# Weights loaded later, pair maxima moved by one transfer, and two groups' operands loaded in pieces

### Which function is being tuned?

```python
# x, ctx: (32, 128, 128) float32; 16 heads of 8
x = x + xattn(layernorm(x), ctx)
#   q, k, v = queries @ Wq + bq, ctx @ Wk + bk, ctx @ Wv + bv, split into heads
#   idx = top_k(norm(q), 64); q, k, v taken at idx
#   attn = softmax(q_s @ k_s.T / sqrt(8)); context = attn @ v_s, set back at idx, else 0
#   return full @ Wo + bo
x = x + ffn(layernorm(x))
#   h = bit_linear(x, w1)          # activations to 8 bits, weights to -1, 0, 1 times mean(abs(w))
#   h = silu(depthwise_conv1d(h))  # conv_w (512, 1, 3), conv_b
#   return bit_linear(h, w2)
```

### What does the change do?

The loads of w1, w2 and Wo leave stage 1 and are issued, with bo, after the move of pair 1 and one transfer of the rows of ones; conv_w and conv_b come after the move of pair 4. The sums of the weights' absolute values on VectorE go from g = 5 of stage 1 to unit 2 of the attention's second group, and their scales follow two groups later than before. The four transfers of a pair's maxima become one, for which the row of the low parts moves from 11 to 39 and nmb is laid out by half, part and head. The operands of groups 6 and 7 are loaded three transfers at a time, between the moves of pairs 2 to 5. TensorE's wait for bo_in ahead of the attention is not touched.

```diff
-    MASK_ROW, HI_ROW, LO_ROW = 3, 7, 11
+    MASK_ROW, HI_ROW, LO_ROW = 3, 7, 39
...
-        nmb = [sb(f"nmb{i}", [128, 2, 2, H], BF16) for i in range(2)]
+        nmb = [sb(f"nmb{i}", [128, 2, 2, 2, HP], BF16) for i in range(2)]
...
         def wait_moved(eng, p):
-            eng.wait_ge(nm_in[p % 2], 64 * (p // 2 + 1))
+            eng.wait_ge(nm_in[p % 2], 16 * (p // 2 + 1))
 
         def move_max(eng, p):
 
             eng.wait_ge(S["nm_ok"], p + 1)
             g, c = p // 2, p % 2 * 2 * T
-            for h in range(2):
-                for part, row in ((0, HI_ROW), (1, LO_ROW)):
-                    r, of = 64 * h + row, H * part + HP * h
-                    eng.dma_start(qop[g][r:r + 1, :, c:c + 2 * T], nmT[p % 2][of:of + HP, :]).then_inc(nm_in[p % 2], 16)
+
+            eng.dma_start(qop[g][HI_ROW:128:LO_ROW - HI_ROW, :, c:c + 2 * T], nmT[p % 2][:, :]).then_inc(nm_in[p % 2], 16)
...
                 sp.dma_start(wo_sb[:, :], Wo).then_inc(S["bo_in"], 16)
+                sp.dma_start(bo_r[:, :], bo.partition_broadcast(128)).then_inc(S["bo_in"], 16)
 
             def load_small_weights():
                 sp.dma_start(cw[:, :, :], conv_w.rearrange("(c p) a k -> p c (a k)", p=128)).then_inc(S["cw_in"], 16)
                 sp.dma_start(bias_all[:, :], conv_b.partition_broadcast(128)).then_inc(S["cw_in"], 16)
-                sp.dma_start(bo_r[:, :], bo.partition_broadcast(128)).then_inc(S["bo_in"], 16)
...
-            def load_products(g):
+            def load_products(g, first=0, last=6):
...
-                if g == 3:
-                    load_weights()
-                if g == 4:
-                    load_small_weights()
...
             store_parts(NG - 1)
             move_max(sp, 1)
-
-            load_products(NG - 2)
             ones_rows(2, 5)
+            load_weights()
+            move_max(sp, 2)
+
+            load_products(NG - 2, 0, 3)
+            move_max(sp, 3)
+            load_products(NG - 2, 3, 6)
+            move_max(sp, 4)
+            load_small_weights()
             ones_rows(NG - 1, 1)
-            load_products(NG - 1)
-            for p in range(2, NP):
+            load_products(NG - 1, 0, 3)
+            move_max(sp, 5)
+            load_products(NG - 1, 3, 6)
+            for p in range(6, NP):
                 move_max(sp, p)
...
-            pool.wait_ge(S["bo_in"], 32)
             pool.wait_ge(S["xn_ok"], NG)
             mask_rows(NSETS - 2)
+            pool.wait_ge(S["bo_in"], 32)
...
-                if g == 5:
-                    dve.wait_ge(S["w2_in"], 32)
-                    chain(dve.tensor_reduce(wabs[:, 0:1], w1_n[:, :, :], AX.XY, ALU.add, apply_absolute_value=True))
-                    chain(dve.tensor_reduce(wabs[:, 1:2], w2_n[:, :], AX.X, ALU.add, apply_absolute_value=True))
...
+            def weight_magnitudes():
+                dve.wait_ge(S["w2_in"], 32)
+                chain(dve.tensor_reduce(wabs[:, 0:1], w1_n[:, :, :], AX.XY, ALU.add, apply_absolute_value=True))
+                chain(dve.tensor_reduce(wabs[:, 1:2], w2_n[:, :], AX.X, ALU.add, apply_absolute_value=True))
+
-            beside = {2: lambda: query_masks(0, NSETS - 1), 12: lambda: weight_scales(), 15: lambda: select_end(m)}
+            beside = {2: lambda: query_masks(0, NSETS - 1), 15: lambda: select_end(m)}
...
-            attend(2, 1)
-            attend(3, 2, {3: lambda: query_masks(NSETS - 1, NSETS)})
+            attend(2, 1, {2: lambda: weight_magnitudes()})
+            attend(3, 2, {3: lambda: query_masks(NSETS - 1, NSETS), 11: lambda: weight_scales()})
...
             def weight_sums():
-                pe.wait_ge(S["mask_ok"], 1)
+                pe.wait_ge(S["x1_ok"], 4)
                 pe.wait_ge(S["w_step"], 2)
...
                     pe.wait_ge(S["mask_ok"], 1 if p == 0 else 2)
+                if p == 4:
+
                     pe.wait_ge(S["w_step"], 3)
...
-                    if t == 0 and n == 5:
+                    if t == 2 and n == 10:
                         weight_sums()
```

More of the change, by code:

```diff
@@ L256, in load_products @@
                 op = op_most[:, g, :, :, :] if g < NG - 1 else op_last[:, :, :, :]
-                for s, kpart, qpart in ((0, 2, 0), (4, 1, 0), (1, 0, 0), (5, 0, 1), (2, 0, 2), (6, 1, 1)):
+                for s, kpart, qpart in ((0, 2, 0), (4, 1, 0), (1, 0, 0), (5, 0, 1), (2, 0, 2), (6, 1, 1))[first:last]:
                     of = scr[g, 0, kpart]
@@ L683, in split @@
                     dve.wait_ge(S["nm_ps"], p - 1)
-                dve.tensor_tensor(nmb[p % 2][:, :, 0, :], negmax[p % 2][:, :, :], negmax[p % 2][:, :, :], ALU.max)\
-                    .then_inc(S["nm_hi"], 1)
+                whole = negmax[p % 2][:, :, :].rearrange("p b (f k) -> p b f k", f=2)
+                dve.tensor_tensor(nmb[p % 2][:, :, :, 0, :], whole, whole, ALU.max).then_inc(S["nm_hi"], 1)
                 dve.wait_ge(S["nm_hi"], p + 1)
-                dve.tensor_tensor(nmb[p % 2][:, :, 1, :], negmax[p % 2][:, :, :], nmb[p % 2][:, :, 0, :], ALU.subtract)\
+                dve.tensor_tensor(nmb[p % 2][:, :, :, 1, :], whole, nmb[p % 2][:, :, :, 0, :], ALU.subtract)\
                     .then_inc(S["nm_lo"], 1)
@@ L1040, in turn_max @@
                     last = pe.transpose(nmbank[0:2 * H, b * T:(b + 1) * T],
-                                        nmb[p % 2][:, b, :, :].rearrange("p c h -> p (c h)"), ident_b[:, :])
+                                        nmb[p % 2][:, b, :, :, :].rearrange("p f c k -> p (f c k)"), ident_b[:, :])
                 last.then_inc(S["nm_ps"], 1)
```

### What did one profiled run look like?

How to read it: one execution, slowest core, us unless ns; L and a number is a source line. 1 busy time by engine, 2 the same in 40 slices (tenths; PEclk the granted TensorE clock), 3 DMA queues, 4 the chain that set the end, 5 groups by cost and what they waited for, 6 DMA issues and landing times.

```text
span 330.3 us, 8340 instructions
## 1 busy us (share of the span) xinstructions
PE 284.9 (86%) x2997; PEld 168.5 (51%) x3002; DVE 252.4 (76%) x822; ACT 218.4 (66%) x407; POOL 83.5 (25%) x132
## 2 busy tenths in 40 slices
PE   0999768478687789999999999859999999999994
PEld 0666445245454456666656666534455555554552
DVE  7368767664898598899989897766789889886575
ACT  1588854065364477778788878744778688687673
POOL 7566855502420999100000001100101101010000
PEclk9999996959597699999999999979999999999996
DMA  5769999999588000000000000000001101101102
GB/s 163 114 178 270 294 259 224 286 325 338 159 200 194 11 6 5 4 4 6 5 5 7 5 4 5 3 0 0 2 0 33 32 2 32 32 1 33 32 2 64
DMA packets 25723, 27.57 MB, mean 83 GB/s; under 512 B 3014, under 2 KB 23878, under 8 KB 24134
## 3 DMA queue, kind: packets, MB, share of 16 engines
q1 hardware_dynamic: 24886, 26.95, 30.8%
q0 software_dynamic: 512, 0.13, 0.2%
q10 hardware_dynamic: 288, 0.00, 0.0%
HBM read 18.16 MB, written 8.39 MB: 80 GB/s over the span
## 4 chain that ended last, share of the span: by engine, by line
PE 56%; DVE 14%; DMA 12%; SPq 6%; issue 4%; POOL 4%; ACT 3%; another core or an unknown queue 1%; DVEq 0%; ACTq 0%
PE bank L1255 25%; PE bank L1032 8%; PE bank L1137 7%; PE bank L996 5%; DVE negmax L676 3%; DMA x_all<-in_x_dram 3%; DMA ctx_sb<-in_ctx_dram 3%; DMA scr<-qkp 3%; DMA op_most<-nmT 3%; SPq L260 3%; PE bank L1164 2%; PE bank L1265 2%; SPq L218 2%; POOL op_most L336 2%; PE bank L1275 2%
## 5 line engine op out<-in xcount | busy, mean ns | idle before, releaser
L676 DVE TENSOR_REDUCE negmax<-bank 128x4 f32<-128x512 f32 x128 | 83.5, 683 | 25.1 <-PE bank L1032 24.9
L468 ACT ACTIVATE probs<-bank 128x512 f32<-128x512 f32 x128 | 74.2, 597 | 28.4 <-PE bank L1124 28.3
L1255 PE MATMUL bank<-w1t,xqT 128*128 128x512 f32 x192 | 88.2, 599 | 0.7 <-ACT xqT L510 0.7
L354 POOL TENSOR_TENSOR rstd<-vare,minus_half 128x4 f32<-128x4 f32 x16 | 16.8, 1049 | 154.3 <-DVE vare L619 154.1
L1032 PE MATMUL bank<-op_most 64*128 64x128 bf16 x448 | 44.3, 231 | 8.4 <-DVE negmax L676 3.9
L1255 PEld LDWEIGHTS bank<-w1t,xqT 128*128 128x128 f32 x192 | 34.3, 190 | 33.6 <-issue 32.5
L1137 PE MATMUL bank<-probs,v_all 128*18 128x128 f32 x1024 | 44.5, 284 | 2.3 <-ACT probs L468 2.0
L1124 PE MATMUL bank<-op_most 64*128 64x128 bf16 x448 | 43.9, 226 | 2.0 <-DMA op_most<-nmT 2.0
L1032 PEld LDWEIGHTS bank<-op_most 64*128 64x128 bf16 x448 | 26.2, 99 | 28.4 <-DVE negmax L676 14.2
L336 POOL MEMSET op_most<- 128x512 f32 x56 | 26.5, 524 | 12.6 <-DMA scr<-op_most 6.5
L1137 PEld LDWEIGHTS bank<-probs,v_all 128*18 128x18 f32 x1024 | 21.9, 99 | 14.5 <-ACT probs L468 6.5
(11 more groups left out here) (136 smaller groups left out, 462.3 us busy)
## 6 DMA issues: line engine op xcount, KB each, us to landing
op_most<-scr SPq DMA_DIRECT2D x42, 256.0 KB, 7.5
scr<-qkp SPq DMA_DIRECT2D x6, 768.0 KB, 5.1
ctx_sb<-in_ctx_dram SPq DMA_DIRECT2D x8, 256.0 KB, 5.9
out_dram<-osb SPq DMA_DIRECT2D x7, 256.0 KB, 2.3
x_all<-in_x_dram SPq DMA_DIRECT2D x3, 512.0 KB, 7.0
scr<-op_most SPq DMA_DIRECT2D x2, 768.0 KB, 9.3
op_last<-scr SPq DMA_DIRECT2D x6, 256.0 KB, 7.0
op_most<-nmT SPq DMA_DIRECT2D x56, 4.0 KB
```

Of the source, the lines that this page charges most:

```text
L468: act.activation(probs[N % PRING][:, :], tbank[n % TRING][:, :], ACT.Exp, scale=SCALE).then_inc(S["exp_ok"], 1)
L676: dve.tensor_reduce(negmax[N // 8 % 2][:, b % 2, h0:h0 + 7:2], sbank[N % SRING][:, :].rearrange("p (h k) -> p h k", h=4), AX.X, ALU.max, n ...
L1255: last = pe.matmul(ybank[b][:, :], xqT[u][:, b, tap:tap + T], w1t[:, tap, :], start=False, stop=(tap == TAPS - 1), skip_group_check=True)
```

### What were the times without the change?

| what | value |
|---|---|
| median of three runs | 332.03 us (331.46 to 332.47) |
| the profiled execution's own time | 332.14 us |
| its span | 330.3 us |
| busy: PE, DVE, ACT, POOL | 284.9, 252.4, 218.4, 83.5 us |
| DMA over the whole span | 27.57 MB, 83 GB/s |
| GB/s in 8.26 us slices from 24.8 to 82.6 us | 270 294 259 224 286 325 338 |
| one VectorE reduction of 128x512 with absolute value (L825) | 679 ns |
| waiting of DVE for L1032 in 0 to 88 us | 13.0 us, longest 5.1 |
| ACT waiting for DMA scr<-qkp in 0 to 88 us | 9.0 us, once |

### What was expected?

Late stage 1 was taken as bound by the DMA queues, with the attention's start paying back the gain: -3.2 + 6.8 - 1.8 + 1.3 = +3.1 us, 335.1 us, 80% range 330 to 338.5; slower 0.73.

### Did it help?

New time over old: 1.0126, so slower.

| | before | changed |
|---|---|---|
| median, in the comparison of the two (six runs each) | 331.17 us (328.99 to 332.47) | 335.79 us (333.13 to 336.52) |
| ratio of the times | | 1.0126, interval 1.0082 to 1.0170 |
| the profiled execution's own time | 332.14 us | 333.13 us |
| its span | 330.3 us | 331.3 us |

The kernel became about 4 us slower. Every ratio in this document compares fast runs alone, with runs of the kernel before made at the same time, so it is not the quotient of two medians shown here.

The account below looks back on a forecast made before the run.

Parts of the forecast that it names:

- Stage 1, forecast to end 3.2 us earlier: Late stage 1, bound by the DMA queues: taking the weights out of the line ends stage 1 3.2 us earlier.
- The step that fell short: In stage 1: the weights, about 0.9 MB by their shapes, at some 290 GB/s are 3.1 us of transfer.
- The start of the attention, forecast to lose 6.8 us: Before the attention's first group: TensorE waits for Wo and bo, starting near 94.4 us instead of 87.6, 6.8 us lost.
- TensorE's wait for the move of pair 2's maxima, forecast as 1.8 us saved: Later in the first group: pair 2's move no longer stands behind twelve operand transfers, ending a wait of 1.8 us.
- The two weight sums on VectorE, forecast to add 1.3 us: Second attention group: sums among the maxima take 2 x 0.68 = 1.4 us of VectorE, most of it, 1.3 us, added.
- The single transfer in steady groups: Steady attention groups: moves ended almost no wait (0.2 of 2.0 us), so one transfer for four brings nothing.

### Why the time came out in range, and the sum behind it did not

**The main cause of the measured outcome.** The changed kernel is slower (335.79 against 331.17 us, ratio 1.0126) because GpSimd's five late additions of bo hold one VectorE operation, rmask, for 3.75 us, with TensorE standing still behind it. (rmask is the mask times the reciprocals of the row sums; ctxn, which TensorE transposes next, is made from it.) Putting those additions early, and nothing else, made the changed kernel 329.72 us, ratio 0.9951. A second loss, TensorE's wait of 7.3 us for bo at the start of the attention, is offset by a shorter stage 1; with that wait moved to the first use of Wo and the additions still late, the kernel took 329.83 us, ratio 0.9992. So the move of the weights, on which the forecast rested, is close to neutral in sum. Medians in us and ratios to the kernel before:

| | additions late | additions early |
|---|---|---|
| kernel before | 331.17 | 330.27 (1.0013) |
| changed, weights back in stage 1 | 334.64 (1.0103) | 329.58 (0.9974) |
| changed, weights in the attention's first group | 335.79 (1.0126) | 329.72 (0.9951) |

Down the last two rows, the place of the weights moves the ratio by 0.0023, less than any interval here. Across them, the place of the additions moves it by 0.013 and 0.0175. In the first row the additions make no difference that the interval (0.9960 to 1.0066) tells from zero.

This rests on the runs, not on the two traces laid side by side. From the copy of pair 1's maxima to that of pair 7's the kernel before took 55.4 us and the changed one 63.0 us, of which 7.3 us are the wait at the start: in this pair of traces the hold ate what the change had saved there and added almost nothing to it. The trace of the changed kernel is only 1.0 us longer than the other, and is not typical of a loss of 4.6 us.

The forecast of 335.1 us lies 0.7 us from the median in part by luck: the terms below miss by several microseconds each, in both directions.

**Stage 1, forecast to end 3.2 us earlier.** The direction was right and the size too small. In the traces of the two kernels the copy of pair 1's maxima went from 87.68 to 79.04 us, 8.6 us; with the weights loaded in stage 1 again it was at 87.22. Single traces vary: four with the weights late had it between 79.0 and 81.9 us, four with the weights in stage 1 between 85.3 and 87.7 us, so the gain is 3.4 to 8.6 us, and 6.3 us by the means. The step that fell short divided the bytes of the weights, about 0.9 MB, by 290 GB/s. The six transfers held the issuing queue for 11.3 us while it was full, 2.33 us for conv_w's 6 KB as for conv_b's 256 KB. That this hold, and not the bytes, set the gain is argued from these rows; no run changed one without the other. The Trainium skill, "DMA: Bandwidth & Descriptors", section "Rules for kernel authors", says that transfers under 64 KB pay mostly overhead and had better be joined; the 2.33 us for 6 KB agree.

**The start of the attention, forecast to lose 6.8 us because TensorE waits for Wo and bo.** This step was right in mechanism and nearly in size: TensorE waited 7.3 us for bo. The transfer landed 3.9 us after its issue rather than 2.6, and the queue had issued it sooner. With the wait moved to the first use of Wo the kernel took 329.83 us; with three more issues ahead of it TensorE's wait grew to 9.3 us and the time to 339.22 us. Stage 1's larger gain pays for it: the attention began 1.3 us earlier than before, where the forecast had it 3.6 us later.

**TensorE's wait for the move of pair 2's maxima, forecast as 1.8 us saved.** The wait went, and the saving was worth nothing. In the kernel before, that wait of TensorE stood between the last selection, after which GpSimd's additions start, and the rmask operation, and TensorE then had the clock of 1.2 GHz until about 113 us. So rmask came up 7.7 us after the selection and met only the last 0.84 us of the additions. In the changed kernel the wait was gone and the clock was at 2.4 GHz there; rmask came up 4.8 us after the selection, although the two weight sums stood ahead of it, and was held longer. From the last selection (maskT) to the end of rmask it is 8.6 us in both traces (107.05 to 115.69, 104.21 to 112.80). That is the missed step of the sum: a gain ahead of a block that ends at a fixed time.

Behind the held operation TensorE waited 3.7 us for ctxn, the clock sank to 1.2 GHz, and the next period, from this ctxn to the following one, took 8.55 us, against 7.12 us in the kernel before, whose low clock lay ahead of rmask. The kernel before had as much low clock in all: between 94 and 120 us both traces have the low clock for about 10 us, and the changed kernel with the additions early for 6.8 us.

This is what the Trainium skill's "SBUF — State Buffer", section "Who interferes with whom", leads one to look for: a VectorE instruction with two SBUF inputs contends with a GpSimd instruction that reads SBUF, and one with a single SBUF input, outside the 2-port modes, does not. The traces agree: rmask has two inputs in SBUF and was held, while the sums (one input) took 0.68 and 0.69 us beside the additions, and 0.67 and 0.69 without them.

**The two weight sums on VectorE, forecast to add 1.3 us.** Not seen as a loss. With late additions they ran in time that rmask would have spent waiting. With the additions early, a change that had them in the second group, the single move and the weights in stage 1 took 329.58 us against 330.27 for the kernel before with the same additions: no cost shows in the time.

The scales that follow the sums do show in the traces, about 1.0 us that the forecast did not have. In all six traces of the change and its variants the period from the copy of pair 6 to that of pair 7 took 8.1 us; in the kernel before and its variant, 7.1 us. In the changed kernel three short operations for the scales (135.88 to 136.44 us) stood ahead of ctxn, and GpSimd began its work on the weights, beside which the operation that writes a pair's maxima to nmb took 0.60 us instead of 0.19. In the kernel before the scales stood in the attention's first group, where TensorE waited 1.4 us for them.

**The single transfer in steady groups** was forecast to bring nothing. With four transfers the changed kernel took 3.4 us more, of which 2.0 us are the longer start. Some of the rest may lie between the copies of pairs 4 and 5: TensorE waited 0.6 us for a move about there, and that period took 7.91 us instead of 7.11. After it neither trace shows a wait for a move.

**What stays open.** From the last nmT copy to the end the kernel before took 128.9 us and 128.0 us (additions early); all six traces of the change and its variants took 130.0 to 131.0 us. After the last attention group TensorE's clock was at 1.2 GHz for about 10 us in the changed kernel, about 3.4 us in the kernel before, and not at all in its variant. These 2 us are part of the 4.6 us between the medians. Whether they belong to the change or to the run, two traces against six don't settle, and no run isolated it. Nor was the sum of both remedies tried (late wait and early additions).

### What carries over to other kernels?

When a helper engine works through a batch beside the main loop, look up which operations of the loop it can hold, and where the batch ends: what is saved ahead of that end is not saved. Before taking a load out of a full queue, read how long its issues hold the queue as well as its bytes, and put the consumer's wait at the first use when the load is moved late. A forecast that lands in range should still be taken apart by terms: here the gain of stage 1, 3 to 5 us more than forecast, and the held operation, about 5 us with its tail, cancelled for the most part.

### What did the runs show that I had not expected?

VectorE was not let in between GpSimd's additions. Five of them took 6.14 us, 1.23 us each; rmask began at 109.05 us, at the very end of the second, and ended only after the fifth, at 112.80. With the late wait, with the weights back in stage 1, and with four moves it began in the third and ended 0.05 to 0.06 us after the fifth (3.27, 3.47 and 3.28 us). So a two-input operation waited for the rest of the row of additions, not for the one that it met. In the kernel before with early additions an nmb operation with two SBUF inputs took 1.31 us and ended at 96.58, where the last of the eight additions, the only one that it met, ended at 96.53. What lets VectorE in is not shown: in the kernel before, GpSimd went on at 115.58 us with an operation of another kind, and rmask still ended at 115.69. The Trainium skill's "SBUF — State Buffer", section "Who interferes with whom", says of a VectorE instruction in a 2-port mode and a GpSimd one that whichever issues first has the shared ports for the whole instruction; here the hold went on over three more instructions.

A transfer of 6 KB in small pieces held the issuing queue for 2.33 us while the DMA was full (conv_w in stage 1), and for 0.45 us in the changed kernel, where it was issued at 120.6 us.
